# Rows of x for the first two tiles: picked by matmuls into PSUM, where they were loaded from DRAM

### What is the reference?

```python
e = jnp.stack([tbl_0[ids[:, 0]], tbl_1[ids[:, 1]], ...], axis=1)   # 2048 x 39 x 16
x0 = xk = e
for idx, (W, b) in enumerate([(w0, b0), (w1, b1), (w2, b2)]):
    z = relu(einsum('bhd,bkd,hks->bsd', x0, xk, W) + b[None, :, None])   # s = 128
    if idx != 2:
        xk = z[:, :64, :]
        direct.append(z[:, 64:, :])
    else:
        direct.append(z)
z = sum(concatenate(direct, axis=1), axis=-1)
h = relu(concatenate([z, dense_ctx], axis=1) @ W_top1 + b_top1)
y = relu(h @ W_top2 + b_top2) @ W_top3
```

### What was edited?

Layer 0 of tiles 0 and 1 takes its rows from PSUM: matmuls of xT with 0/1 matrices (pick, pick3, copied from the identity) write x3 into z2 and tp, and the rolled rows into the two-bank tensors sprod and z1. VectorE does the products and low parts of both tiles' layer 0, where GpSimd did tile 1's, and layer 1 of tile 0 begins behind both. Each of tile 0's eight xbc loads has a semaphore, and these loads are issued right behind the save of xT; the first xroll load is that of tile 2. VectorE copies xT out of PSUM for block 0, where ScalarE did; GpSimd subtracts the weights' high parts for layers 1 and 2, where VectorE did, and gathers 26, 8 and 5 rows of block 1 around tile 2's layer 0, where it gathered 31, 4 and 4.

```diff
-        z0, z1, z2 = [ps("z0_0"), ps("z0_1")], [ps("z1_0"), ps("z1_1")], ps("z2")
+        z0, z2 = [ps("z0_0"), ps("z0_1")], ps("z2")
+        z1_pair = ctx.enter_context(nc.psum_tensor("z1", [P, 2, COLS], fp32))
+        z1 = [z1_pair[:, n, :] for n in range(2)]
...
+        FIRST_TILES = 2
+        PICKED = [(t, k) for t in range(FIRST_TILES) for k in range(N0)]
+        def picked_bank(n):
+            return (sprod, z1_pair)[n % 2]
+        def first_source(g, k):
+            return (sprod0, prod[:, 0, :, :])[(S0 * g + k) % 2]
+        TILE0 = [*pieces(0, LATE.start)][:1] + [*pieces(LATE.stop, C1)][:2] + [*pieces(0, LATE.start)][1:] \
+            + [*pieces(LATE.stop, C1)][2:] + [*pieces(LATE.start, LATE.stop)]
+        assert len(TILE0) == len(tile0_in) and sum(n for _, n in TILE0) == C1
+        def tile0_piece(chunk):
+            return next(n for n, (c, m) in enumerate(TILE0) if c <= chunk < c + m)
...
-            load_x3(0, 0)
-            for k in (0, 3, 1, 2):
-                load_unit0(0, 0, k)
-            load_early(0, 0)
-            load_x3(0, 1)
-            refill_units0(0, 0, 0, (0,))
-            load_late(0, 0)
-            refill_units0(0, 0, 0, (1, 3, 2))
+            for (c, n), landed in zip(TILE0, tile0_in):
+                first = x_dram[0, roll(c):roll(c) + 1, 0:COLS]
+                rolled = bass.AP(first.tensor, first.offset, [[row, P], [ROLL * row, n], [1, COLS]])
+                sp.dma_start(xbc[:, 0, c:c + n, :], rolled).then_inc(landed, 16)
+            sp.wait_ge(sprod0_ready, S0)
+            sp.wait_ge(prod0_ready, 1)
+            load_x3(0, 2)
+            for k in (0, 1):
+                load_unit0(0, 2, k)
             sp.wait_ge(w_lo_ready, 3)
             load_early(0, 1)
-            load_x3(0, 2)
-            refill_units0(1, 0, 1, (0, 1))
+            for k in (3, 2):
+                load_unit0(0, 2, k)
             load_late(0, 1)
-            refill_units0(1, 0, 1, (3, 2))
+            sp.wait_ge(sprod0_ready, FIRST_TILES * S0)
+            sp.wait_ge(prod0_ready, FIRST_TILES)
...
-            BLOCK1 = (31, 35)
+            BLOCK1 = (26, 34)
             pool.wait_ge(idx_in, 16)
             gather(range(FIELDS))
+            for n in (1, 2):
+                pool.wait_ge(w_hi_ready, n + 1)
+                nc.gpsimd.tensor_tensor(w_lo[n][:, :, :], staged[n][:, :, :], w_hi[n][:, :, :],
+                                        ALU.subtract).then_inc(w_lo_ready, 1)
             pool.wait_ge(transposed, XT_HALVES)
             pool.wait_ge(idx_in, 32)
             gather(range(BLOCK1[0]))
-            layer0(0, 1)
...
-            for t in range(XT_HALVES):
-                save_transposed(0, t)
             act.wait_ge(w_in, W_LOADS * 16)
+            act.wait_ge(w_pad, 2)
             for n in (1, 2):
                 nc.scalar.activation(w_hi[n][:, :, :], staged[n][:, :, :], ACT.Copy).then_inc(w_hi_ready, 1)
...
-            for k in range(S0):
-                round0(0, 0, k)
+            for t, bank in enumerate((z2, tp)):
+                act.wait_ge(x3_picked, t + 1)
+                nc.scalar.activation(x3[0:R0, t, :], bank[0:R0, :], ACT.Copy).then_inc(x3_copied, 1)
+                if t == 0:
+                    round0(0, 0, 0)
+                    round0(0, 0, 1)
+            round0(0, 0, 2)
+            round0(1, 1, 0)
             feed0(0, 0)
+            round0(1, 1, 1)
+            round0(1, 1, 2)
             splits = [u for u in first_units() if u.split]
-            round_high(splits[:2])
-            round0(1, 1, 0)
-            round_high(splits[2:3])
-            round0(1, 1, 1)
-            round_high(splits[3:])
-            round0(1, 1, 2)
+            round_high(splits)
             feed1(0, 0, count(L, 1))
...
+            dve.wait_ge(w_hi_ready, 1)
+            nc.vector.tensor_tensor(w_lo[0][0:R0, :, :], staged[0][0:R0, :, :], w_hi[0][0:R0, :, :],
+                                    ALU.subtract).then_inc(w_lo_ready, 1)
+            dve.wait_ge(ident_ok, 1)
+            for first in range(0, WRAP, FIELDS):
+                n = min(FIELDS, WRAP - first)
+                nc.vector.tensor_copy(pick[:, first:first + n], ident[0:2 * FIELDS, 0:2 * n:2]).then_inc(picks_ok, 1)
+            for u in range(U0):
+                nc.vector.tensor_copy(pick3[:, u * U0_ROWS:u * U0_ROWS + FIELDS],
+                                      ident[0:2 * FIELDS, 0:2 * FIELDS:2]).then_inc(picks_ok, 1)
+                nc.vector.tensor_copy(pick3[:, u * U0_ROWS + FIELDS:(u + 1) * U0_ROWS],
+                                      ident[0:2 * FIELDS, 0:1]).then_inc(picks_ok, 1)
+            for h in range(XT_HALVES):
+                dve.wait_ge(transposed, h + 1)
+                nc.vector.tensor_copy(xT[:, h * 512:(h + 1) * 512], tp[0:2 * FIELDS, :]).then_inc(xT_ready, 1)
...
+                def multiply0(n):
+                    g, k = PICKED[n]
+                    split, _, chunks = UNITS0[k]
+                    dve.wait_ge(picked, n + 1)
+                    if split:
+                        j = S0 * g + k
+                        if j >= 2:
+                            dve.wait_ge(lo0_ready, j - 1)
+                        out, ready = first_source(g, k), sprod0_ready
+                    else:
+                        if g > 0:
+                            dve.wait_ge(l0_used, N0 * g)
+                        out, ready = prod0, prod0_ready
+                    nc.vector.tensor_tensor(out[0:R0, 0:chunks, :],
+                                            x3[0:R0, g, :].unsqueeze(1).to_broadcast([R0, chunks, COLS]),
+                                            picked_bank(n)[0:R0, 0:chunks, :], ALU.mult).then_inc(ready, 1)
+                def subtract_high0(n):
+                    g, k = PICKED[n]
+                    if not UNITS0[k][0]:
+                        return
+                    dve.wait_ge(hi0_ready, S0 * g + k + 1)
+                    if used0(g, k) > 0:
+                        dve.wait_ge(l0_used, used0(g, k))
+                    nc.vector.tensor_tensor(p0_lo[0:R0, buf0(g, k), :, :], first_source(g, k)[0:R0, :, :],
+                                            p0_hi[0:R0, buf0(g, k), :, :], ALU.subtract).then_inc(lo0_ready, 1)
+                for n, (g, k) in enumerate(PICKED):
+                    if k == 0:
+                        dve.wait_ge(x3_copied, g + 1)
+                    multiply0(n)
+                    if n > 0:
+                        subtract_high0(n - 1)
+                subtract_high0(len(PICKED) - 1)
+            def first_layer1():
+                pending, landed = None, 0
+                for u in first_units():
+                    for n in range(landed, tile0_piece(u.chunk + u.chunks - 1) + 1):
+                        dve.wait_ge(tile0_in[n], 16)
+                        landed = n + 1
+                    if u.split:
+                        dve.wait_ge(lo_ready, u.number + S_RING)
+                    else:
+                        dve.wait_ge(plain_used, u.number + 1)
+                    multiply(u, 0)
+                    if pending is not None:
+                        subtract_high(pending)
+                    pending = u if u.split else None
             first_layer0()
             dve.nop().then_inc(lo_ready, S_RING)
-            run_layer1(first_units(), 0, 0, 1)
+            dve.nop().then_inc(early_in[0], EARLY_LOADS * 16)
+            dve.nop().then_inc(late_in[0], LATE_LOADS * 16)
+            dve.wait_ge(xk_ready[0], 2)
+            dve.wait_ge(lo0_ready, FIRST_TILES * S0)
+            first_layer1()
...
+            PICK_OPS = len(range(0, WRAP, FIELDS)) + 2 * U0
+            def pick_x3(t, bank):
+                pe.wait_ge(xT_ready, t + 1)
+                nc.tensor.matmul(bank[0:R0, :], pick3[:, :], xT[:, t * COLS:(t + 1) * COLS],
+                                 start=True, stop=True).then_inc(x3_picked, 1)
+            def pick_unit(n):
+                t, k = PICKED[n]
+                _, c, chunks = UNITS0[k]
+                if n >= 2:
+                    of = PICKED[n - 2]
+                    if UNITS0[of[1]][0]:
+                        pe.wait_ge(sprod0_ready, S0 * of[0] + of[1] + 1)
+                    else:
+                        pe.wait_ge(prod0_ready, of[0] + 1)
+                for j in range(chunks):
+                    last = nc.tensor.matmul(picked_bank(n)[0:R0, j, :], pick[:, U0 * (c + j):U0 * (c + j) + R0],
+                                            xT[:, t * COLS:(t + 1) * COLS], start=True, stop=True)
+                last.then_inc(picked, 1)
+            transpose_half(0, 0)
+            transpose_half(0, 1)
+            pe.wait_ge(picks_ok, PICK_OPS)
+            pick_x3(0, z2)
+            pick_unit(0)
+            pick_unit(1)
+            pick_x3(1, tp)
             pe.wait_ge(w_lo_ready, 3)
-            Layer0(0, 0, [0] * C0).behind(0)
-            contract(first_units(), z1[0], 1, Layer0(1, 1, SPREAD_FIRST), begins=True, ends=True)
```

(31 more changed lines are left out.)

### Where does the old version spend its time?

How to read it: one execution, slowest core, us unless ns; L and a number is a source line. 1 busy time by engine, 2 the same in 40 slices (tenths; PEclk the granted TensorE clock), 3 DMA queues, 4 the chain that set the end, 5 groups by cost and what they waited for, 6 DMA issues and landing times.

```text
span 2571.4 us, 27765 instructions
## 1 busy us (share of the span) xinstructions
PE 2456.9 (96%) x7872; PEld 1477.1 (57%) x7872; DVE 2208.3 (86%) x1873; ACT 1101.8 (43%) x1284; POOL 1750.4 (68%) x1262
## 2 busy tenths in 40 slices
PE   0599899999999999999999999999999999999999
PEld 0355566666666666666666666666666666666643
DVE  1497799999999999999999999999999999999940
ACT  0244344444444444444444444444444444444422
POOL 6667677786777678776777678677767877555210
PEclk9899999999999999999999999999999999999999
DMA  7857666887777677877776788776766788657310
GB/s 209 239 163 227 207 202 183 232 210 211 208 226 215 203 204 208 226 209 215 203 239 199 182 233 217 213 202 221 223 201 199 208 221 228 208 192 229 116 50 0
DMA packets 302381, 513.26 MB, mean 200 GB/s; under 512 B 31481, under 2 KB 67182, under 8 KB 302348
## 3 DMA queue, kind: packets, MB, share of 16 engines
q1 hardware_dynamic: 281420, 505.77, 67.1%
q0 software_dynamic: 20928, 7.12, 2.8%
HBM read 489.05 MB, written 32.06 MB: 203 GB/s over the span
## 4 chain that ended last, share of the span: by engine, by line
PE 89%; POOL 1%; DMA 1%; issue 1%; DVE 1%; ACT 0%; SPq 0%; POOLq 0%; ACTq 0%; DVEq 0%
PE z L864 44%; PE z L826 13%; PE z L827 13%; PE z L831 13%; PE z L887 2%; PE z L961 1%; DMA xroll<-x_transposed 1%; POOL emb L449 1%; DVE p_lo L742 1%; PE tp L820 0%; PE z L949 0%; PE z L951 0%; DVE prod L735 0%; PE z L950 0%; POOL sprod L482 0%
## 5 line engine op out<-in xcount | busy, mean ns | idle before, releaser
L864 PE MATMUL z<-prod,w 128*128 128x512 f32 x2816 | 1306.9, 594 | 0.0
L607 ACT ACTIVATE p_hi<-sprod 128x1024 fp32r<-128x1024 f32 x576 | 588.9, 1022 | 874.6 <-DVE sprod L735 865.5
L826 PE MATMUL z<-p_hi,w_hi 128*128 128x512 f32 (+1 forms) x1536 | 862.6, 562 | 39.8 <-ACT p_hi L590 21.5
L735 DVE TENSOR_TENSOR prod<-z,xbc 128x1024 f32<-128x1024 f32 x704 | 849.8, 1215 | 0.0
L742 DVE TENSOR_TENSOR p_lo<-sprod,p_hi 128x1024 fp32r<-128x1024 f32 x576 | 705.6, 1225 | 128.4 <-ACT p_hi L607 125.7
L864 PEld LDWEIGHTS z<-prod,w 128*128 128x128 f32 x2816 | 534.4, 190 | 450.8 <-issue 398.5
L735 DVE TENSOR_TENSOR sprod<-z,xbc 128x1024 f32<-128x1024 f32 x576 | 709.7, 1232 | 70.6 <-ACT z L574 41.1
L489 POOL TENSOR_TENSOR p_lo<-sprod,p_hi 120x1024 fp32r<-120x1024 f32 x189 | 450.8, 2385 | 432.2 <-ACT p_hi L590 431.3
L449 POOL DMA_INDIRECT emb<-tbl,idx x624 | 596.8, 956 | 193.9 <-issue 172.2
L827 PE MATMUL z<-p_hi,w_lo 128*128 128x512 f32 (+1 forms) x1536 | 609.4, 397 | 0.0
L831 PE MATMUL z<-p_lo,w_hi 128*128 128x512 f32 (+1 forms) x1536 | 516.3, 397 | 12.3 <-POOL p_lo L489 11.9
(11 more groups left out here) (52 smaller groups left out, 328.6 us busy)
## 6 DMA issues: line engine op xcount, KB each, us to landing
xbc<-x_transposed SPq DMA_DIRECT2D x192, 768.0 KB, 11.4
xroll<-x_transposed SPq DMA_DIRECT2D x192, 512.0 KB, 11.0
xbc<-x_transposed SPq DMA_DIRECT2D x192, 512.0 KB, 12.1
xbc<-x_transposed SPq DMA_DIRECT2D x64, 1024.0 KB, 8.7
x_transposed<-xT SPq DMA_DIRECT2D x64, 312.0 KB
xroll<-x_transposed SPq DMA_DIRECT2D x64, 256.0 KB, 13.1
xbc<-x_transposed SPq DMA_DIRECT2D x64, 256.0 KB, 11.8
x<-x_transposed SPq DMA_DIRECT2D x192, 80.0 KB
```

The lines of the kernel that those rows point to most:

```text
L607: nc.scalar.activation(p_hi[:, u.buf, :, :], sprod[:, :, :], ACT.Copy).then_inc(hi_ready, 1)
L735: nc.vector.tensor_tensor(out[:, 0:n, :], xk[:, :].unsqueeze(1).to_broadcast([P, n, COLS]), xbc[:, b, c:c + n, :], ALU.mult).then_inc(read ...
L826: nc.tensor.matmul(out, w_hi, hi, start=start, stop=False)
L864: last = nc.tensor.matmul(z[:, :], w[n][:, u.chunk + j - SPLIT_CHUNKS[n], :], prod[:, u.buf, j, :], start=begin and j == 0, stop=end and j ...
```

### How fast was the old version?

| what | value |
|---|---|
| time, median of 3 runs (lowest to highest) | 2572.46 us (2571.67 to 2573.07) |
| the profiled execution: its own time / its span | 2573.19 us / 2571.4 us |
| busy share of the span: TensorE, VectorE, ScalarE, GpSimd | 96%, 86%, 43%, 68% |
| TensorE busy in 0 to 54 us, 54 to 64 us, 64 to 76 us | 0.00, 2.10, 0.00 us |
| TensorE busy in 76 to 97 us, 97 to 116 us, 116 to 128 us | 11.54, 13.21, 12.00 us |
| TensorE busy in 128 to 160, 200 to 260, 260 to 320 us | 28.07, 54.65, 51.39 us |

### What was expected?

TensorE, busy throughout from 400 to 2400 us, was taken as the bound, so only an earlier start could win. Picks, layer 0 and layer 1 summed to layer 2 some 22 us sooner, nearly all kept: 2551 us, range 2544 to 2562.

### What happened to the run time?

Change in run time: -0.66%.

The changed kernel takes 2555.83 us (median of 4 runs, 2554.8 to 2556.5) beside 2572.34 us before on the same chip (4 runs, 2571.67 to 2573.07): a ratio of 0.9934, 95% interval 0.9921 to 0.9947, so 16.5 us or 0.66% faster. The span of the profiled execution is 2554.5 us where it was 2571.4.

The account below looks back on a forecast made before the run.

Parts of the forecast that it names:

- The first product comes near 62 us: Start of tile 0's layer 0: picking from about 57 us, about 5 us for two chunks and x3; 73.80 before.
- at most 3.39 us: Start of layer 0, TensorE: the claimed time of two f32 matmuls at the low clock.
- Layer 0 of both tiles is done at about 83 us, with some 4 us of waits: VectorE, layer 0: six split units of about 2.5 us, two plain of 0.7, some 4 us waits, to about 83.
- Layer 1 of tile 0 needs 18.5 us: VectorE, layer 1 of tile 0: five times 2.5 and five times 1.2 us, ending at about 103 us.
- Loads that no longer stand behind those of layer 0: Layer 1 of tile 0: its loads, free of layer 0's and awaited piece by piece, allow 18.5 us there.
- Layer 2 begins near 106 us, 22 us sooner: Start of layer 2, after layer 1's feed: near 106 us instead of 128.07, some 22 us sooner.
- Nearly all: From layer 2 to the kernel's end: nearly all 22 us reach the end, as block 1's transposes move forward with TensorE.
- The feared way to slower: Block 1's later GpSimd gathers: TensorE waits some 10 us more, about 2582 us; chance of slower by over 0.2% 0.04.

### Why was the prediction right, and where it was off?

The forecast of a faster kernel, 2551 us and 2544 to 2562, held: 2555.83 us. The main cause of the gain is what it rested on, and it forecast more of it (some 21 us) than came (16.5). Picking rows of x by matmuls into PSUM takes the trip through DRAM out of layer 0 of the first two tiles: with the picks alone undone (the rows loaded from DRAM again) and all else of the change in place, the kernel took 2576.37 us, 3.3 us more than before, where with them it gains 16.5.

- "The first product comes near 62 us": it came at 62.24, where it had come at 73.80. The price of two f32 matmuls at the low clock was read a little low: "at most 3.39 us" comes from a row of before at whose end the granted clock rose (0.50 from 119 to 120 us, 1.00 from 121 to 122); two picked chunks took 3.62 us.
- "Layer 0 of both tiles is done at about 83 us, with some 4 us of waits": this is the term that was mis-sized. It was done at 87.86 (86.64 plus 1.22). VectorE's waits from the first product on add up to 9.9 us in the timeline (2.12, 2.77, 1.74, 1.25, 1.82 and 0.22), not 4. The first three, 6.6 us, fall while TensorE ran the picks and the first passes at the low level of its clock, to about 74 us. With 48 matmuls of no use put ahead of the picks, which raised the clock, the waits came to 4.0 us (0.42, 0.22, 1.32, 1.82 and 0.22), layer 1 began at 79.02 us instead of 87.95, and the kernel took 2552.44 us. The sum priced the first picks at the low level and said nothing of the level of the rest; the 4 us fit the high one. The trace of before had shown layer 0's passes still 0.43 us apart, at the low level, to its end (87.66 and 88.09 us).
- "Layer 1 of tile 0 needs 18.5 us" of VectorE: it took 18.0, from 87.95 to 105.96, without a wait, where before it took 23.0 with one of 4.05 us for a high part and one of 1.03 for a load. With tile 1's layer 0 put back on GpSimd, its rows loaded from DRAM, VectorE waited 14.79 us at one place in layer 1 and the kernel took 2564.04 us, 9.3 us faster than before instead of 16.5.
- "Loads that no longer stand behind those of layer 0" (the xbc loads of layer 1): true, and a smaller part. With 7 chunks of unused loads put back ahead of them layer 2 began 4.2 us later, and the kernel took 2560.08 us.
- "Layer 2 begins near 106 us, 22 us sooner": 110.68, 17.4 sooner. The 4.7 us that lack are those of layer 0. With the clock raised layer 2 began at 107.07, 3.6 sooner still, though layer 1 began 8.9 sooner: it then waited 4.1 us for xbc loads, the next limit.
- "Nearly all" of it reaches the end: 16.5 of 17.4 us did. The long stretch behind 400 us has no idle TensorE in either kernel, and the chain through block 1's rows moved forward with TensorE: its wait of some 18 us for xroll began at 200.33 us before and begins at 185.28 now.
- The feared way to slower, GpSimd late with tile 2's low parts, didn't come: TensorE's waits for GpSimd's low parts are 11.0 us in all where they were 11.9. GpSimd does wait 11.19 us for the first high part of tile 2's layer 0, which ScalarE's order puts behind layer 1's feed; 17.4 us gained at layer 2 are 15.9 at 267.92 us, from where on the chain of waits is TensorE's own work, and that the 1.5 us lost between come from this wait is argued from the trace only.
- That each of tile 0's loads has a semaphore was taken as a help. In the changed kernel VectorE waited for none of them, though the last landed near 93 us (issued at 72.7, 20.7 us to land), when layer 1 was under way; what the semaphores earn over the two groups of before isn't shown. Undoing them alone wasn't tried, and neither were the subtraction of weights on GpSimd (5.20 us there, where the forecast had about 6), the copies of xT on VectorE and the new split of block 1's gathers.

On the clock, the Trainium skill, "TensorE: Matmul & The Clock Gate", Part 1, says that the array starts throttled and that activity releases it. The trace agrees for the 48 matmuls, behind which the picks ran at the high level. It disagrees, by the busy time in the profile, for the picks: they kept TensorE busy for nearly 13 us on end, from 56.80 to 69.67, and the clock stayed low.

### What carries over to other kernels?

A stage that waits for data on its way through DRAM can take it from an idle TensorE instead: a matmul with a 0/1 matrix writes shifted rows to PSUM, where VectorE reads them at the speed of SBUF (1.22 us for 120x1024 here, 1.23 from SBUF). Price such matmuls at the low level of the clock (3.62 us for two chunks here, 1.88 at the high level), all of them, until a trace shows the rise; when the start of a kernel is a chain of three limits (picks, products, loads), easing one shows the next within a few microseconds. And look at what else stands in the stage that is to start sooner: with tile 1's layer 0 left on GpSimd and its rows in DRAM, 10.1 of the 17.4 us gained at layer 2 were lost again.

### What did the runs show of the hardware that wasn't expected?

- A TensorE that is busy without a pause doesn't always rise to the high clock. In f32 picks of 78 rows it stayed low from 56.80 to 69.67 us, and passes 0.23 us apart came only after the three-pass contractions had begun (from 69.67 us on, by 75.05). The runs with GpSimd on tile 1 and with the unused loads show the same: the first passes 0.23 us apart follow 70.77 and 72.07 us, behind their first contractions. With 48 matmuls of rounded weights ahead, the picks ran at the high level from the start (1.88 us for two chunks instead of 3.62) and kept it. What about the picks kept the clock low isn't shown: no run changed their type or their rows.
- The granted clock column reads 1.00 from 64 to 76 us although passes there start 0.42 us apart up to 72.59; before the change, passes start 0.43 us apart from 133 to 136 us, where the column reads 0.50, and just as far apart at 87.66 us, in a stretch (76 to 90 us) where it reads 1.00. In these two traces the column reads 1.00 at the low level ahead of the first change of clock that it shows; there the distance of equal passes tells the level.
- With the picks undone, loads of 512 KB issued right behind 3 MB of others (73.65 to 79.54 us) landed after 18.8 us (median of three); in the changed kernel the first xbc load, of 1 MB with no load just ahead of it, landed after 7.9.
